# Attention slots regrouped: bands and scores of two images together, values of two together, banks and first iteration rearranged

## What was changed

In iterations 1 to 6, slots 0 and 4 now hold the bands of two images and then the scores of two, slots 2 and 6 the values of two images, the second of them in the bank of the transposes (`pt_ps`). The two score banks become banks 4 and 5 of the common table, and bands and scores there alternate between the rings. The stored scores have a buffer more. On the SyncE queue both images' bands are stored before either is loaded. `PLAN` is rearranged to fit. In the beginning two filler products go, the second quad's load comes before three weight loads, its variance step before the third split of weights, the addition of the output bias moves from the first iteration to the second, and the first output projection is computed in two pieces of four and two chunks.

```diff
-PRE_BANKS, POST_BANKS = (0, 1), (2, 3)
+PRE_BANKS, POST_BANKS, SCORE_BANKS = (0, 1), (2, 3), (4, 5)
...
-LAG_SUMS, LAG_PROBS, LAG_VALUES = 1, 2, 3
+LAG_SUMS, LAG_PROBS, LAG_VALUES, LAG_PAIR = 1, 2, 3, 5
...
 PLAN = {
-    (0, 0): [("wo", 0)],
-    (0, 1): [("xt", 0)],
-    (1, 0): [("wo", 1), ("qk", 0), ("qk", 1)],
-    (1, 1): [("qk", 2), ("qk", 3), ("qk", 4)],
-    (1, 2): [("qk", 5)],
-    (2, 0): [("qk", 6), ("qk", 7)],
-    (2, 2): [("wo", 2), ("norm2", 0)],
-    (3, 0): [("v", 0), ("norm2", 1)],
-    (3, 2): [("v", 1)],
-    (4, 0): [("x2t", 0)],
-    (4, 1): [("v", 2), ("bias", 0)],
-    (5, 0): [("up", 0), ("up", 1)],
+    (0, 0): [("xt", 0)],
+    (0, 1): [("wo", 0)],
+    (1, 0): [("qk", 0), ("qk", 1), ("qk", 2)],
+    (1, 1): [("qk", 3), ("qk", 4)],
+    (2, 1): [("qk", 5), ("qk", 6), ("qk", 7)],
+    (2, 2): [("wo", 1)],
+    (3, 0): [("wo", 2), ("norm2", 0)],
+    (3, 1): [("v", 0)],
+    (3, 2): [("norm2", 1)],
+    (4, 0): [("v", 1)],
+    (4, 1): [("x2t", 0), ("v", 2), ("bias", 0)],
+    (4, 2): [("norm1", 0)],
+    (5, 0): [("up", 0), ("up", 1), ("norm1", 1)],
     (5, 1): [("up", 2), ("up", 3)],
     (5, 2): [("up", 4), ("up", 5)],
-    (6, 1): [("down", 0), ("norm1", 0)],
-    (7, 0): [("down", 1), ("norm1", 1)],
-    (7, 2): [("down", 2)],
+    (6, 0): [("down", 0)],
+    (6, 1): [("down", 1)],
+    (7, 1): [("down", 2)],
 }
 PLAN_FIRST = {
...
-    (5, 0): [("v", 1), ("bias", 0)],
+    (5, 0): [("v", 1)],
...
-FIRST_WO, LAST_WO = (7, 0), (7, 1)
+FIRST_WO, FIRST_REST, FIRST_BIAS, LAST_WO = (7, 0), (7, 2), (0, 1), (7, 1)
+FIRST_CHUNKS = 4
...
-        items.append(("wo", q, 0))
+        items.insert(0, ("wo", q, 0))
+    if q == 0 and (slot, part) == FIRST_REST:
+        items.append(("wo_rest", q, 0))
+    if q == 1 and (slot, part) == FIRST_BIAS:
+        items.append(("bias", q, 0))
     if q == NQ - 1 and (slot, part) == LAST_WO:
         items.append(("wo", q, 0))
     return items
...
     return q in (0, NQ - 1)
+def paired(q, slot):
+    return not edge(q) and slot % 4 == 0
+def valued(q, slot):
+    return not edge(q) and slot % 4 == 2
 def probs_ahead(q, slot):
-    return slot % 2 == 0 and not edge(q) and slot != GELU_AT[q] + 1
-def rel_image(q, slot):
-    if slot % 2 or q + slot // 4 >= NQ:
-        return None
-    return q + slot // 4, (slot // 2 + 2) % G
+    return paired(q, slot)
+def rel_images(q, slot):
+    if slot % 2 or q + slot // 4 >= NQ or valued(q, slot):
+        return []
+    first = q + slot // 4, (slot // 2 + 2) % G
+    return [first, (first[0], first[1] + 1)] if paired(q, slot) else [first]
+def score_images(q, slot):
+    if slot % 2 or valued(q, slot):
+        return []
+    return [slot // 2, slot // 2 + 1] if paired(q, slot) else [slot // 2]
...
-    table, used, turn = {}, [0] * BANKS, {}
+    table, used, turn = {}, [0] * (BANKS + len(SCORE_BANKS)), {}
     for q, item in product_order():
-        if q in (None, 0):
+        pair = q is not None and q < NQ and not edge(q)
+        if item[0] == "scores":
+            ring = POST_BANKS if pair and item[2] % 2 == 0 else SCORE_BANKS
+        elif item[0] == "rel" and pair:
+            ring = SCORE_BANKS if item[2] % 2 == 0 else PRE_BANKS
+        elif item[0] == "wo" and q == 0:
+            ring = POST_BANKS
+        elif q in (None, 0):
             ring = tuple(range(BANKS))
...
         else:
-            ring = PRE_BANKS if item[0] in ("xt", "qk", "v", "rel") else POST_BANKS
+            ring = PRE_BANKS if item[0] in ("xt", "qk", "v") else POST_BANKS
         for use in bank_uses(*item):
...
-        st_sb = sb("st_sb", [T, 2, HH, T])
+        st_sb = sb("st_sb", [T, 2, 2, HH, T])
...
-        work_ps = [psum(f"work_ps{b}") for b in range(BANKS)]
+        work_ps = [psum(f"work_ps{b}") for b in range(BANKS)] + s_ps
...
-                for half in range(2):
-                    wait(sp, st_evac[half], n - REL_RING + 1)
+                if n >= REL_RING:
+                    for half in range(2):
+                        evacuated(sp, "scores", (n - REL_RING) // G, (n - REL_RING) % G, half)
                 for a, b in R_READS:
                     sp.dma_start(rel_sb[a:b, n % REL_RING].rearrange("p h s t -> p (h s) t"),
                                  r_skewed[n, a:b]).then_inc(rel_ld[n % REL_RING], 16)
-            def skew(q, img):
-                store_band(q, img)
-                load_band(q, img)
+            def skew(q, *images):
+                for img in images:
+                    store_band(q, img)
+                for img in images:
+                    load_band(q, img)
...
-            sp.dma_start(b_in[:, :], ins["b_in"]).then_inc(ld["bin"], 16)
-            sp.dma_start(w_o[:, :, :].rearrange("p c d -> p (c d)"), ins["w_o"]).then_inc(ld["o"], 16)
-            sp.dma_start(w_out[:, :, :].rearrange("p m d -> p (m d)"), ins["w_out"]).then_inc(ld["out"], 16)
             sp.wait_ge(fine_wr, FINE_WRITES * 16)
...
             load_quad(1, 1)
+            sp.dma_start(b_in[:, :], ins["b_in"]).then_inc(ld["bin"], 16)
+            sp.dma_start(w_o[:, :, :].rearrange("p c d -> p (c d)"), ins["w_o"]).then_inc(ld["o"], 16)
+            sp.dma_start(w_out[:, :, :].rearrange("p m d -> p (m d)"), ins["w_out"]).then_inc(ld["out"], 16)
...
-                if q > 0:
+                if q == NQ - 1:
                     skew(q, 2)
                     skew(q, 3)
+                elif q > 0:
+                    skew(q, 2, 3)
                 if q + 2 < NQ:
                     load_quad(q + 2, q % 2)
                 if q == 0:
...
                     load_band(1, 1)
                 elif q + 1 < NQ:
                     move_values(q + 1, (q + 1) % 2, range(len(TILES)))
-                    skew(q + 1, 0)
-                    skew(q + 1, 1)
+                    skew(q + 1, 0, 1)
...
+            work["norm1"](1, 1, 0)
             split(2)
-            work["norm1"](1, 1, 0)
             pool.wait_ge(ld["const"], 32)
+            pool.wait_ge(ln1_step, 18)
...
-            keep_streaming(3)
+            keep_streaming(2)
...
-            def content(where):
-                if where is None or where[2] % 2:
-                    return
-                q, par, k, _ = where
-                img, n = k // 2, image(where)[0]
-                if k == 0:
+            def content(q, par, img):
+                if img == 0:
                     for i in range(2 * QM):
                         evacuated(pe, "qk", q, i)
-                for half in range(2):
-                    wait(pe, st_evac[half], n)
+                uses = [take("scores", q, img, half) for half in range(2)]
                 tok = slice(img * T, (img + 1) * T)
...
                             first = img * T + t0
-                            last = nc.tensor.matmul(s_ps[half][t0:t0 + n, hh * T:(hh + 1) * T],
+                            last = nc.tensor.matmul(uses[half][0][t0:t0 + n, hh * T:(hh + 1) * T],
                                                     q_sb[p:p + KD, par, hh, first:first + n],
                                                     k_sb[p:p + KD, par, hh, tok], start=True, stop=True)
                         if hh == HH - 1:
-                            last.then_inc(st_full[half], 1)
+                            last.then_inc(uses[half][1], 1)
...
-            def weighted_values(where):
+            def weighted_values(where, ps=ot_ps):
                 if where is None or where[2] % 2 == 0:
                     return
                 q, par, k, a = where
...
                 if img == 0:
                     pe.wait_ge(v_moved, (q + 1) * 16 * len(V_MOVES))
                 pe.wait_ge(pt_evac, a + 1)
-                wait(pe, ot_evac, n)
+                if ps is ot_ps:
+                    wait(pe, ot_evac, n)
                 for half in range(2):
...
                         row, c = 32 * (piece % 4), half * (OC // 2) + piece // 4
-                        last = nc.tensor.matmul(ot_ps[row:row + 32, c * T:(c + 1) * T],
+                        last = nc.tensor.matmul(ps[row:row + 32, c * T:(c + 1) * T],
                                                 v_sb[0:T, par, img, 2 * hh + half, v0:v0 + 32],
                                                 pt_sb[:, buf, hh, :], start=True, stop=True)
...
+                chunks = FIRST_CHUNKS if q == 0 and j == 0 else OC
+                for c in range(chunks):
                     last = nc.tensor.matmul(bank[0:rows, 0:D], ot_sb[:, c, t0:t0 + rows], w_o[:, c, :],
                                             start=(c == 0), stop=(c == OC - 1))
-                last.then_inc(full, 1)
+                if chunks == OC:
+                    last.then_inc(full, 1)
+            def wo_rest(q, par, j):
+                t0, rows = TILES[j]
+                bank, _ = BANK_OF[("wo", q, j, 0)]
+                for c in range(FIRST_CHUNKS, OC):
+                    last = nc.tensor.matmul(work_ps[bank][0:rows, 0:D], ot_sb[:, c, t0:t0 + rows], w_o[:, c, :],
```

(116 more changed lines are left out.)

## The program it belongs to

```python
h = concat([cls_tok, patches(8) @ W0 + b0, patches(16) @ W1 + b1, patches(32) @ W2 + b2], axis=1)  # 32 images, 85 tokens, 192 wide
# attention on layernorm(h): 8 heads, keys 64 wide, values 96 wide
content = einsum('bhtk,bhsk->bhts', q + r_w_bias, k)
rel = relative_shift(einsum('bhtk,rhk->bhtr', q + r_r_bias, pos_emb @ Wrk))
attn = softmax(content + rel)
h = h + einsum('bhts,bhsv->bhtv', attn, v) @ Wo + bo
# 768 hidden units
h = h + gelu(layernorm(h) @ in_weight.T + in_bias) @ out_weight
```

## The kernel as it stood

| what | value |
|---|---|
| median of 3 runs | 409.85 us (408.05 to 410.44) |
| profiled execution: time, span | 410.12 us, 408.0 us |
| TensorE matmul busy | 390.7 us (96%) |
| VectorE busy | 259.8 us (64%) |
| ScalarE busy | 176.5 us (43%) |
| GpSimd busy | 91.8 us (22%) |
| granted clock, mean | 0.992 |

### Its profile

How to read it: one execution, slowest core, us unless ns; L and a number is a source line. 1 busy time by engine, 2 the same in 40 slices (tenths; PEclk the granted TensorE clock), 3 DMA queues, 4 the chain that set the end, 5 groups by cost and what they waited for, 6 DMA issues and landing times.

```text
span 408.0 us, 15488 instructions
## 1 busy us (share of the span) xinstructions
PE 390.7 (96%) x6562; PEld 358.1 (88%) x6562; DVE 259.8 (64%) x678; ACT 176.5 (43%) x356; POOL 91.8 (22%) x125
## 2 busy tenths in 40 slices
PE   8999979979999999999999999999999998999897
PEld 4997969969989999999999898999998997898787
DVE  1126468986748675796759674967588575874521
ACT  0032536433572347433762357244733475337431
POOL 3013722321222122311312121302231131231200
PEclk9999989989999999999999999999999999999999
DMA  8967765641434243422443143414442234320000
GB/s 304 392 176 212 248 153 137 169 106 44 115 84 106 55 102 96 110 72 54 103 117 91 45 120 86 106 37 111 107 97 64 57 76 118 88 64 11 12 17 26
DMA packets 43700, 43.72 MB, mean 107 GB/s; under 512 B 27040, under 2 KB 35568, under 8 KB 43536
## 3 DMA queue, kind: packets, MB, share of 16 engines
q1 hardware_dynamic: 41312, 39.30, 37.2%
q10 hardware_dynamic: 2288, 3.41, 2.4%
q0 software_dynamic: 32, 0.02, 0.0%
HBM read 20.11 MB, written 14.27 MB: 84 GB/s over the span
## 4 chain that ended last, share of the span: by engine, by line
PE 83%; DVE 7%; issue 3%; DMA 2%; SPq 1%; ACT 1%; POOL 1%; POOLq 0%; DVEq 0%; ACTq 0%
PE work_ps L784 11%; PE work_ps L896 11%; PE work_ps L937 10%; PE work_ps L922 10%; PE work_ps L798 8%; PE work_ps L810 7%; PE ot_ps L882 7%; PE s_ps L851 5%; PE work_ps L751 5%; PE pt_ps L864 5%; DMA h_in<-h_scratch 2%; PE pt_ps L708 2%; PE work_ps L769 1%; PE work_ps L907 1%; DVE arena_r L1206 1%
## 5 line engine op out<-in xcount | busy, mean ns | idle before, releaser
L669 POOL TENSOR_TENSOR arena_p<-arena_p,precip 85x340 f32<-85x340 f32 x64 | 48.0, 750 | 221.3 <-DVE precip L1240 221.3
L1238 DVE TENSOR_REDUCE psums<-arena_p 85x4 f32<-85x340 f32 x64 | 31.5, 492 | 42.1 <-ACT arena_p L1019 41.9
L1019 ACT ACTIVATE arena_p<-shifted 85x340 f32<-85x340 f32 x64 | 30.4, 486 | 62.1 <-DVE shifted L1229 62.0
L896 PE MATMUL work_ps<-w_o,arena_o 128*114 128x192 f32 (+1 forms) x288 | 51.2, 327 | 1.3 <-ACT arena_o L1037 1.3
L937 PE MATMUL work_ps<-w_out,hid 128*114 128x192 f32 (+1 forms) x288 | 51.3, 329 | 0.1
L1206 DVE TENSOR_TENSOR arena_r<-work_ps,rel_bias 85x464 f32<-85x464 f32 x64 | 37.7, 629 | 18.7 <-PE work_ps L810 18.7
L896 PEld LDWEIGHTS work_ps<-w_o,arena_o 128*114 128x114 f32 (+1 forms) x288 | 46.0, 178 | 1.7 <-issue 1.6
L937 PEld LDWEIGHTS work_ps<-w_out,hid 128*114 128x114 f32 (+1 forms) x288 | 45.9, 178 | 1.3 <-issue 0.9
L1028 ACT COPY arena_p<-pt_ps 85x340 f32<-85x340 f32 x64 | 27.9, 435 | 43.5 <-PE pt_ps L864 43.3
L882 PE MATMUL ot_ps<-arena_p,arena_v 85*32 85x85 f32 x1536 | 35.2, 238 | 1.8 <-ACT arena_p L1028 1.8
L1229 DVE TENSOR_TENSOR shifted<-st_sb,smax 85x340 f32<-85x340 f32 x64 | 35.2, 550 | 2.2
(11 more groups left out here) (121 smaller groups left out, 750.6 us busy)
## 6 DMA issues: line engine op xcount, KB each, us to landing
r_scratch<-arena_r SPq DMA_DIRECT2D x64, 116.0 KB
arena_r<-r_scratch SPq DMA_DIRECT2D x32, 212.5 KB
arena_v<-v_tiles SPq DMA_DIRECT2D x16, 240.0 KB
arena_v<-v_tiles SPq DMA_DIRECT2D x16, 144.0 KB
r_scratch<-arena_r SPq DMA_DIRECT2D x32, 58.0 KB
out_h<-y_sb SPq DMA_DIRECT2D x16, 85.5 KB
h_scratch<-arena_p SPq DMA_DIRECT2D x14, 96.0 KB, 2.1
h_in<-h_scratch SPq DMA_DIRECT2D x14, 85.5 KB
```

The source lines that it names most:

```text
L669: nc.gpsimd.tensor_tensor(probn[:, buf], prob[:, buf], precip[:, buf].unsqueeze(2).to_broadcast([T, HH, T]), ALU.mult).then_inc(probn_done, 1)
L896: last = nc.tensor.matmul(bank[0:rows, 0:D], ot_sb[:, c, t0:t0 + rows], w_o[:, c, :], start=(c == 0), stop=(c == OC - 1))
```

## On the chip

Run time went up by 6.0%.

The changed kernel takes 434.6 us (median of 4 runs, 431.63 to 435.87) against 410.1 us for the kernel before: a ratio of 1.060, 95% interval 1.055 to 1.065. The forecast was 405.0 us. The 410.1 us is the median of four runs, of which one (415.22 us) was in a slower state of the chip, and all ratios here leave such runs out. The profiled run of the changed kernel is the shortest of its four, 431.63 us.

A forecast was written before the change was run, and what follows sets the result against it. The prediction took TensorE, 96% of the span, to bound the middle iterations, which would come out even. The beginning's 3 + 0.95 + 0.5, about 4.5 us, took 409.85 to 405.3 us; it forecast 405.0 us, range 400.5 to 410.5.

The forecast's parts named there:

- The middle: Six middle iterations: about 3 us gained from pairing against 3 us of new bank waits, so no net change.
- The count for the bank itself: Paired bursts: first image's bands evacuated, banks free at about 2.3 us; TensorE arrives for the second image's scores at about 2.5.
- The term for waits: Paired bursts of six middle iterations: new bank waits allowed at 0.5 us in each iteration, 3 us together.
- The gain of 0.4 to 0.6 us for each iteration: Middle iterations: four fewer operand shape changes between values and bands, two fewer lone transpose groups; about 3 us over six.
- The 0.1 us for each change: Middle iterations: estimated saving for each operand shape change or lone group of transposes that pairing removes.
- The beginning: Start and first iteration: 3 us of waits, 0.95 us for one filler product and 0.5 us for another, about 4.5 us.
- The wait for the residual addition: End of the first iteration: TensorE's 2.1 us wait, part of 4.4 us of waits of which 3 us were to go.
- the one for the normalized rows: Beginning: TensorE's 2.3 us wait for the second quad's rows, part of 4.4 us of waits of which 3 were to go.
- The strongest way to the other side: Paired bursts: VectorE late to most, 0.7 us more each for TensorE, 8.4 us over twelve, ending at about 413 us.

## Afterwards

### Why the prediction was wrong

**The main cause.** TensorE stood for VectorE and ScalarE: what it asked of them came late, since it stood in their order behind steps that waited themselves. Of the 23.9 us by which the second to seventh iteration grew, 16.4 us are waits for them: 6.1 us at the `qk` products for ScalarE's `q_sb` copy, 5.1 us at the `up` products and 3.8 us at the first `qk` product for VectorE's subtractions, and once 1.4 us at the scores (6.1 + 5.1 + 3.8 + 1.4). Before, waits with a named engine were 1.4 us in all of these iterations. The rest of the 23.9 us is mostly pauses with no engine named (below) and 3.2 us more of TensorE's busy time. Four changes of order alone, with the grouping untouched, brought 434.6 us down to 420.0 us. Moving the exponential of slot 0 behind two of ScalarE's copies gave the most, 8.2 us.

Two things meet here. With bands and scores of two images in one burst, VectorE has eight evacuations in a row (4.1 us in one of them), and maximum, shift and exponential stand behind them. And the new `PLAN` took away what TensorE used to do in that time: it moved one of two output projections (2.1 us) out from between the burst and the first `qk` product. From the transposes behind the burst to the exponential and the first `qk` products, before and then after (start us, us):

```profile
175.00 0.53 PE L864 MATMUL pt_ps<-ident,arena_p 85*85 85x85 f32 x4
...
177.94 2.12 PE L896 MATMUL work_ps<-w_o,arena_o 128*114 128x192 f32 x12
...
179.35 0.49 ACT L1019 ACTIVATE arena_p<-shifted 85x340 f32<-85x340 f32 x1 [0.73 <-DVE shifted L1229]
...
179.79 0.42 PE L784 MATMUL work_ps<-x_hi,w_hi 128*128 128x340 f32 x1
```

```profile
186.33 0.53 PE L894 MATMUL pt_ps<-ident,arena_p 85*85 85x85 f32 x4
...
189.11 0.45 PE L819 MATMUL work_ps<-x_hi,w_hi 128*128 128x340 f32 x1
...
190.80 0.49 ACT L1064 ACTIVATE arena_p<-shifted 85x340 f32<-85x340 f32 x1 [2.79 <-DVE shifted L1277]
...
191.77 0.42 PE L819 MATMUL work_ps<-x_hi,w_hi 128*128 128x340 f32 x1 [0.81 <-ACT q_sb L1046]
```

Counted from the burst's end, the exponential is hardly later than before (4.47 us against 4.35; in five middle iterations 4.47 to 4.94 against 4.34 to 5.01), but TensorE reaches the first `qk` product 2.0 us sooner (2.78 us against 4.79) and finds the copy behind the exponential not done. So the new plan has a part in these waits, not the grouping alone. How they share stays open: no run had the grouped bursts with the old plan, or the new plan without them. Putting transposes and dense products between the bands and the scores of the burst instead made it 24 us slower than the kernel it was tried on (449.2 against 424.9 us).

**The second cause.** TensorE paused 6.3 us inside or next to the long bursts of these iterations, with no engine named, before 1.4 us. One such pause in the changed kernel, TensorE's timeline:

```profile
297.29 1.00 PE L845 MATMUL s_ps<-p_sb,q_sb 64*32 64x116 f32 x48
...
299.89 0.64 PE L881 MATMUL s_ps<-k_sb,q_sb 64*32 64x85 f32 x32
302.81 0.47 PE L881 MATMUL s_ps<-k_sb,q_sb 64*32 64x85 f32 x16 [2.27 <-issue]
```

It falls after 32 of 48 scores, and the code waits for banks only ahead of the first, so it is no semaphore. A packet of the DMA queue q8 ("instruction") runs from 300.4 to 301.3 us. The page counts 52 such packets for TensorE's 13,116 instructions (6558 matmuls, 6558 weight loads), some 250 each, and the burst needs 384 in 3.3 us. The pauses go with these packets: in the traces of all ten kernels there are 56 pauses of 0.2 us or more with no engine named, and 54 of them end 1.2 to 1.6 us after such a packet has landed, stretches that make up 5% of the time. With dense products between bands and scores, the pauses fell from 6.5 to 0.6 us in the whole execution, though that kernel also waited 21 us more for VectorE. So the instruction supply is the likely cause; a run that changes nothing else was not tried. The Trainium skill ("Runtime: NRT & Kernel Launch", Instruction fetch mechanics) has the instructions come in blocks of 256 and calls the fetch mostly hidden; the block size agrees with this trace (0.85 MB in 52 packets), and if the supply is the cause, it was not hidden here in long bursts of small products.

**The steps, one by one.**

- The middle was said to come out even, 3 us gained and 3 us of bank waits (0.5 us in each of six iterations). This is the step that failed: the six iterations grew by 23.9 us. The count for the bank itself was right. The first image's bands were to be out 2.3 us after the start of the burst and TensorE to come for their banks at 2.5; in the trace they are out at 2.3 us (182.28 to 184.59) and it comes at 2.6. The bank wait behind them came once, 1.4 us. But I counted the evacuations only as far as the next bank and not on to what VectorE and ScalarE have in line behind them: the subtraction for the low half of the next input, the maximum and shift, the exponential, and the `q_sb` copy behind that. Nor did I ask when the new plan sends TensorE there. The term for waits, 3 us in the forecast, measured 16.4 us.
- The gain of 0.4 to 0.6 us for each iteration from fewer changes of operand shape isn't there. The 0.1 us for each change rested on no row. The first of two values costs 0.92 us instead of 1.03, but the two grouped bursts of an iteration cost 6.7 us where four bursts of one image cost 6.62. With the waits mended a pause-free iteration lasts 43.8 us, before 43.65 to 44.30.
- The forecast took the rearranged `PLAN` for granted. Beside the output projection above, it moved the transposed feed-forward input behind ScalarE's 1.28 us table load and behind VectorE's shift, which now runs beside GpSimd's bias addition and takes 2.16 us: 0.7 to 0.9 us of TensorE's time in each iteration. Moving VectorE's subtraction ahead of the shift alone gave no gain (433.45 us), and moving the casts ahead of the table load took 1.5 us off the kernel that it was tried on, with intervals that overlap; with both, the waits went.
- The first grouped burst needs the band of image 1 two slots earlier, and the queue of the first iteration was left as it was. VectorE waited 2.45 us for it, TensorE 3.8 us behind, and 6.8 us at half clock followed (before: 3.4 us, from the end of the 2.1 us wait for the residual addition on). The prediction never asked when a transfer lands. With both bands stored and loaded ahead of the value moves the second iteration became 3.6 us shorter (47.6 us).
- The beginning was to give 4.5 us (and 409.85 less 4.5 is 405.35, not the 405.0 forecast). The second iteration starts 3.4 us earlier in the changed kernel, but with these edits alone the kernel took 411.7 us, 0.5% more than before. The wait for the residual addition went, but the one for the normalized rows, which I counted in, stayed at 2.2 us.
- The strongest way to the other side, late VectorE at twelve bursts for 413 us, had the right engine, but placed its lateness at the burst itself and had a third of the size (8.4 us of 24.5).

What is left of the loss with the four changes of order, 420.0 us against 411.7 us with the new beginning alone, is by the traces mostly pauses (6.3 us in the six iterations, 2.5 us with the new beginning alone) and 3.8 us of waits for VectorE in the second iteration.

### What to carry to other kernels

When work is grouped on the busiest engine, or moved in its plan, lay out the in-order queues of the others from the burst on, down to the last step that the busiest engine will ask for, rather than only to the next bank; a step that waits there holds everything behind it, related or not. When a mend takes nothing off, read which engine now holds the same instruction: two holders in parallel each hide the other. Check what a consumer that moved earlier gets by DMA, and what the queue has ahead of it.

### What the runs showed of the hardware

- VectorE's subtraction of two SBUF operands takes 0.51 us alone, 0.77 us where GpSimd's 0.75 us normalization runs beside it, and 2.12 to 2.16 us where its bias addition of 1.4 us follows that. In the changed kernel 27 of 64 are of the second kind and 7 of the third, before 4 and 1. The Trainium skill ("SBUF — State Buffer", Who interferes with whom) says that a VectorE instruction with two SBUF inputs contends with a GpSimd instruction that reads SBUF; the trace agrees.
- In 6 of the 12 grouped bursts of the changed kernel (384 TensorE instructions in 3.3 us) TensorE paused for 0.2 to 2.3 us with no engine named. In ten traces 54 of the 56 such pauses of 0.2 us or more end 1.2 to 1.6 us after a packet of the instruction queue has landed.
- After the 3.8 us wait of the second iteration TensorE's granted clock fell to half (1.2 GHz) for 6.8 us; with that wait down to 1.2 us it stayed full there. In four other runs with 3.9 to 4.5 us of waiting at the same place the stretch at half clock that began in or behind the wait lasted 3.4, 6.8, 10.2 and 13.7 us.
